# Bucket sums of sorted messages placed beside the scatters, in four parts

## What was changed

The edges are cut into four parts of 13 rounds. Within each part the messages are sorted by bucket by themselves, every bucket padded to a multiple of 256 rows (512 before), so that a block of 512 rows has two halves with a bucket each: 312 blocks, with two additions each. From round 14 on each filter round also takes six blocks of an earlier part: their loads, their matrices of ones and zeros, their products and their additions stand in the same engines' programs between the groups. What is left, from block 228 on, follows the filter rounds.

The softplus' relu moves from VectorE to ScalarE and is written over its own PSUM input, the rows at the edges' places take one PSUM bank instead of two in turn, and the node numbers 0 to 127 stand in the other. The loaded rows move to the buffer `hT`. The addresses of the buckets are loaded two at a time and with no check of their bounds. The clears are of 256 rows: 208 in the first layer and 196 in the second (before: 104 of 512 rows in the second). The sorting in the second layer works in two buffers instead of four.

The core of the diff (left out: the part-wise counts, starts and bases of the buckets, and buffers):

```diff
-CLEARS = STEPS
-TAIL = CLEARS - NB
+SLOTS = 6
+HALF = GROUP // 2
+PARTS = 4
 ROUNDS = GROUPS // UNROLL
 COUNTED = -(-NB // UNROLL)
-assert STEPS == 2 * ROUNDS and CLEARS == 2 * ROUNDS and COUNTED + 2 + 8 < ROUNDS and STEP <= 2 * UNROLL
-SLOTS = 6
-SORTED = -(-(GROUPS + NB) // SLOTS) * SLOTS
-assert CLEARS >= NB + SORTED - GROUPS
-SPARE = SORTED + NB
+PART_ROUNDS, PART_TILES, PART_STEPS = ROUNDS // PARTS, GROUPS * TILES // PARTS, STEPS // PARTS
+FULL_HALVES = PART_TILES // 2
+PART_HALVES = -(-(FULL_HALVES + NB) // (2 * SLOTS)) * 2 * SLOTS
+SUM_ROUNDS = PART_HALVES // (2 * SLOTS)
+HALVES = PARTS * PART_HALVES
+SUMS = HALVES // 2
+SPARE = HALVES
+LAG = PART_ROUNDS + 1
+TAILS, HEADS = PARTS * (PART_HALVES - FULL_HALVES), PARTS * NB
+CLEARS = TAILS + HEADS
...
-        sorted_rows = G[:, :, :].rearrange("p u w -> p (u w)")[:, 0:SLOTS * TILES * ROW].rearrange(
-            "p (u t w) -> p u t w", u=SLOTS, w=ROW)
-        hot128 = M[:, :, 0:TILES * P].rearrange("p s (t n) -> p s t n", n=P)
+        sorted_rows = hT[:, 0:SLOTS * TILES * ROW].rearrange("p (u t w) -> p u t w", u=SLOTS, w=ROW)
+        hot128 = M[:, :, :].rearrange("p s w -> p (s w)")[:, 0:3 * TILES * P].rearrange(
+            "p (s t n) -> p s t n", s=3, n=P)
+        sums_at = [range(0, 1), range(1, 3), range(3, 4), range(4, 6)]
...
+                def load_rows(r, u):
+
+                    g = r * SLOTS + u
+                    if not (isinstance(g, int) and g < SLOTS):
+                        sp.wait_ge(s_seg1, g - SLOTS + 1)
+                    sp.dma_start(sorted_rows[:, u, :, :], sorted_d[bass.ds(g * GROUP, GROUP), :].rearrange(
+                        "(t p) w -> p t w", p=P)).then_inc(s_row[u], 16)
+
+                def scattered(p):
+
+                    for u in range(UNROLL):
+                        sp.wait_ge(s_G[u], (LAYERS * ROUNDS + (p + 1) * PART_ROUNDS) * TILES * 16)
+
+                def filter_loads(i, sums=False):
+                    for u in range(UNROLL):
+                        load_window(LAYERS, i * UNROLL + u, u)
+                        load_rel(i * UNROLL + u + 2, (u + 2) % UNROLL)
+                        load_f(i, u)
+                        if sums:
+                            for k in sums_at[u]:
+                                load_rows(i - LAG, k)
+
                 for u in range(UNROLL):
                     load_f(0, u)
                     load_window(LAYERS, u, u)
                     load_rel(u + 2, (u + 2) % UNROLL)
-                with sp.Fori(1, GROUPS // UNROLL, 1) as i:
-                    for u in range(UNROLL):
-                        load_window(LAYERS, i * UNROLL + u, u)
-                        load_rel(i * UNROLL + u + 2, (u + 2) % UNROLL)
-                        load_f(i, u)
-                load_f(GROUPS // UNROLL, 0)
-
-                def load_rows(i, u):
-
-                    g = i * SLOTS + u
-                    if not (isinstance(g, int) and g < SLOTS):
-                        sp.wait_ge(s_seg1, g - SLOTS + 1)
-                    sp.dma_start(sorted_rows[:, u, :, :], sorted_d[bass.ds(g * GROUP, GROUP), :].rearrange(
-                        "(t p) w -> p t w", p=P)).then_inc(s_row[u], 16)
-
-                for u in range(UNROLL):
-                    sp.wait_ge(s_G[u], (LAYERS + 1) * (GROUPS // UNROLL) * TILES * 16)
+                with sp.Fori(1, LAG, 1) as i:
+                    filter_loads(i)
                 sp.wait_ge(s_clear, 16 * CLEARS)
+                for p in range(PARTS - 1):
+                    scattered(p)
+                    first = LAG + p * PART_ROUNDS
+                    if p == 0:
+                        filter_loads(first, sums=True)
+                        first += 1
+                    with sp.Fori(first, min(LAG + (p + 1) * PART_ROUNDS, ROUNDS), 1) as i:
+                        filter_loads(i, sums=True)
+                load_f(ROUNDS, 0)
                 for u in range(SLOTS):
-                    load_rows(0, u)
-                with sp.Fori(1, SORTED // SLOTS, 1) as i:
+                    load_rows(ROUNDS - LAG, u)
+                scattered(PARTS - 1)
+                with sp.Fori(ROUNDS - LAG + 1, PARTS * SUM_ROUNDS, 1) as r:
                     for u in range(SLOTS):
-                        load_rows(i, u)
+                        load_rows(r, u)
...
-            def clear_part(n):
-
-                to = act.value_load(zero_list[0:1, bass.ds(n, 1)], min_val=0, max_val=SPARE + NB - 1)
-                act.dma_start(sorted_d[bass.ds(to * GROUP, GROUP), :].rearrange("(t p) w -> p t w", p=P),
-                              zero_rows.unsqueeze(1).to_broadcast([P, TILES, ROW])).then_inc(s_clear, 16)
-
-            def edge_round(l, i, first=False):
+            def clear(half):
+
+                act.dma_start(sorted_d[bass.ds(half * HALF, HALF), :].rearrange("(t p) w -> p t w", p=P),
+                              zero_rows.unsqueeze(1).to_broadcast([P, TILES // 2, ROW])).then_inc(s_clear, 16)
+
+            def edge_round(l, i, p=0, first=False, heads=True):
                 for u in range(UNROLL):
-                    edge_step(l, i * UNROLL + u, u)
+                    g = i * UNROLL + u
+                    edge_step(l, g, u)
+                    if l == 0:
+                        clear(g + p * (PART_HALVES - PART_ROUNDS * UNROLL) + FULL_HALVES)
                     if l == 1 and u % 2 == 0:
                         copy_prefix(2 * i + u // 2, u // 2, first)
-                    if l == 1 and u % 2 == 1:
-                        clear_part(2 * i + u // 2)
+                    if l == 1 and heads:
+                        clear(act.value_load(zero_list[0:1, bass.ds(g, 1)], min_val=0, max_val=SPARE + NB - 1))
...
+                act.activation(PX[:, s, :], PX[:, s, :], ACT.Relu, bias=bf1_col[:, 0:1]).then_inc(s_q, 1)
...
-                    act.activation(xj_b[:, u % 2, :], PO[:, u % 2, :], ACT.Copy).then_inc(s_xj, 1)
+                    act.activation(xj_b[:, u % 2, :], PO[:, 0, :], ACT.Copy).then_inc(s_xj, 1)
...
+                    pe.wait_ge(s_xj, g)
                 if not (isinstance(g, int) and g < 2):
-                    pe.wait_ge(s_xj, g - 1)
                     pe.wait_ge(s_prod, g - 1)
                 for j in range(TILES):
-                    mm = pe.matmul(PO[:, u % 2, j * D:(j + 1) * D], hotT[:, u % 2, j * P:(j + 1) * P],
+                    mm = pe.matmul(PO[:, 0, j * D:(j + 1) * D], hotT[:, u % 2, j * P:(j + 1) * P],
...
+            def sum_sorted(r, u):
+
+                g = r * SLOTS + u
+                pe.wait_ge(s_hot128, g + 1)
+                if not (isinstance(g, int) and g < 2):
+                    pe.wait_ge(s_acc1, g - 1)
+                for j in range(TILES):
+                    mm = pe.matmul(PT[:, u % 2, j // 2 * P:(j // 2 + 1) * P], sorted_rows[:, u, j, 0:D],
+                                   hot128[:, u % 3, j, :], start=(j % 2 == 0), stop=(j % 2 == 1))
+                mm.then_inc(s_seg1, 1)
+
+            def filter_round(i, r=None, first=False):
                 for u in range(UNROLL):
                     filter_step(i, u)
+                    if r is not None and not (first and u == 0):
+                        for k in sums_at[u - 1]:
+                            sum_sorted(r if u else r - 1, k)
+
+            hidden(0, 0, 0, 0)
+            filter_round(0)
+            with pe.Fori(1, LAG, 1) as i:
+                filter_round(i)
+            filter_round(LAG, 0, first=True)
+            with pe.Fori(LAG + 1, ROUNDS, 1) as i:
+                filter_round(i, i - LAG)
+            for k in sums_at[UNROLL - 1]:
+                sum_sorted(ROUNDS - LAG - 1, k)
+            with pe.Fori(ROUNDS - LAG, PARTS * SUM_ROUNDS, 1) as r:
+                for u in range(SLOTS):
+                    sum_sorted(r, u)
...
             def shifted_softplus(c, s):
 
-                dve.wait_ge(s_abs, c + 1)
-                if not (isinstance(c, int) and c < 1):
-                    dve.wait_ge(s_sp, c)
-                dve.tensor_scalar(q_b, PX[:, s, :], bf1_col[:, 0:1], 0.0, ALU.add, ALU.max).then_inc(s_q, 1)
                 dve.wait_ge(s_q, c + 1)
                 dve.wait_ge(s_ln, c + 1)
                 if not (isinstance(c, int) and c < 2):
                     dve.wait_ge(s_Y, c - 1)
-                dve.scalar_tensor_tensor(out=sp_b[:, s, :], in0=q_b, scalar=-LOG2, in1=l_b,
+                dve.scalar_tensor_tensor(out=sp_b[:, s, :], in0=PX[:, s, :], scalar=-LOG2, in1=l_b,
...
+            def hot_nodes(r, u):
+                g = r * SLOTS + u
+                dve.wait_ge(s_row[u], 16 * (r + 1))
+                if not (isinstance(g, int) and g < 3):
+                    dve.wait_ge(s_seg1, g - 2)
+                dve.tensor_tensor(out=hot128[:, u % 3, :, :],
+                                  in0=PO[:, 1, 0:P].unsqueeze(1).to_broadcast([P, TILES, P]),
                                   in1=sorted_rows[:, u, :, D:ROW].to_broadcast([P, TILES, P]),
```

(163 more changed lines are left out.)

89 lines of the change are left out of this document (29 added, 60 removed).

## What the kernel has to compute

```python
# first network, three layers
m = mlp(concat([h[dst], h[src] - h[dst]]), phi_w1, phi_b1, phi_w2, phi_b2)
agg = segment_sum(m, dst, num_segments=n) / deg
h = relu(mlp(agg, psi_w1, psi_b1, psi_w2, psi_b2)) + h       # third layer: no relu, no h
x = layernorm(x + h)

# second network; ssp(t) = softplus(t) - log 2
h = x @ W_in2f
Wij = (ssp(edge_attr_20 @ W_f1 + b_f1) @ W_f2 + b_f2) * edge_weight[:, None]
agg = segment_sum(h[dst] * Wij, src, num_segments=n_atoms)
x = layernorm(x + ssp(agg @ W_o1 + b_o1) @ W_o2 + b_o2)
```

## Baseline

| | before |
|---|---|
| median time | 5136.39 us |
| the profiled execution's own time | 5130.53 us |
| its span in the trace | 5128.5 us |
| TensorE (PE) busy | 4527.6 us, 88% |
| GpSimd (POOL) busy | 3347.1 us, 65% |
| VectorE (DVE) busy | 2721.2 us, 53% |
| ScalarE (ACT) busy | 1390.0 us, 27% |
| shares of the chain that ended last | POOL 30%, issue 24%, PE 20%, DMA 11%, DVE 9% |

### Its profile

The page is one execution under the profiler, slowest core; times in us unless marked ns, Lnnn a source line. Parts: engine busy times, 40 slices in busy tenths (PEclk is TensorE's granted clock), DMA queues, the critical chain, the costliest instruction groups (busy, mean ns, idle before and its releaser), DMA issues.

```text
span 5128.5 us, 90587 instructions
## 1 busy us (share of the span) xinstructions
PE 4527.6 (88%) x21741; PEld 3637.2 (71%) x21741; DVE 2721.2 (53%) x6299; ACT 1390.0 (27%) x1895; POOL 3347.1 (65%) x3531
## 2 busy tenths in 40 slices
PE   6999999989799999999789889888698989897995
PEld 5788888875788888886677777776455555554884
DVE  5554434436455555556444444445655555555777
ACT  2222222214222222223222222221344444443002
POOL 5777777763777777774677777774377777777000
PEclk7555555559555555557655555556855555555997
DMA  6555555543666666664555555553333333333883
GB/s 231 143 143 144 144 143 143 143 126 139 165 170 169 168 170 168 170 167 133 150 143 144 143 144 144 143 144 88 93 93 92 92 94 92 92 93 90 231 230 84
DMA packets 647114, 717.53 MB, mean 140 GB/s; under 512 B 116264, under 2 KB 548423, under 8 KB 646811
## 3 DMA queue, kind: packets, MB, share of 16 engines
q0 software_dynamic: 146432, 382.32, 26.7%
q1 hardware_dynamic: 445724, 307.22, 23.9%
q10 hardware_dynamic: 54912, 27.48, 2.0%
HBM read 573.69 MB, written 142.98 MB: 140 GB/s over the span
## 4 chain that ended last, share of the span: by engine, by line
POOL 30%; issue 24%; PE 20%; DMA 11%; DVE 9%; ACT 3%; DVEq 2%; POOLq 1%; SPq 0%; ACTq 0%
POOL G L636 27%; DMA G<-B_table,idx 8%; PE PO L899 5%; PE PX L1057 4%; PE PX L1129 4%; PE PX L1108 3%; DMA sorted_messages<-G,idx 2%; POOL sorted_messages L639 2%; DVE agg L1685 1%; DVE M L1372 1%; PE PO L1100 1%; PE PX L1104 1%; DVE agg L1690 1%; DVE M L1741 1%; ACT M L716 1%
## 5 line engine op out<-in xcount | busy, mean ns | idle before, releaser
L636 POOL DMA_INDIRECT G<-B_table,idx x2496 | 2372.1, 950 | 771.6 <-issue 732.0
L899 PEld LDWEIGHTS PO<-hot,M 128*128 128x128 f32 x9984 | 2182.6, 331 | 533.3 <-ACT M L716 354.2
L899 PE MATMUL PO<-hot,M 128*128 128x42 f32 x9984 | 2248.8, 418 | 296.1 <-ACT M L716 292.4
L1372 DVE TENSOR_TENSOR M<-PX,G 128x1024 f32<-128x1024 f32 x624 | 763.9, 1224 | 1565.6 <-DMA G<-B_table,idx 1536.5
L716 ACT ACTIVATE M<-M 128x1024 f32<-128x1024 f32 x624 | 659.6, 1057 | 2428.0 <-DVE M L1372 2424.1
L639 POOL DMA_INDIRECT sorted_messages<-G,idx x832 | 798.2, 959 | 270.3 <-issue 223.2
L917 PE MATMUL PX<-A,hotT 126*128 126x256 bf16 x2496 | 648.0, 415 | 24.4 <-issue 10.4
L1057 PE MATMUL PX<-agg,wf 20*128 20x512 f32 x418 | 412.2, 1084 | 12.3 <-DMA agg<-in_fT 12.3
L1108 PEld LDWEIGHTS PX<-wf,agg 128*128 128x128 f32 x1664 | 392.0, 324 | 17.1
L917 PEld LDWEIGHTS PX<-A,hotT 126*128 126x128 bf16 x2496 | 330.5, 152 | 103.2 <-issue 26.5
L1108 PE MATMUL PX<-wf,agg 128*128 128x128 f32 x1664 | 389.0, 413 | 0.0
(11 more groups left out here) (208 smaller groups left out, 3366.7 us busy)
## 6 DMA issues: line engine op xcount, KB each, us to landing
rel<-relative_targets SPq DMA_DIRECT2D x834, 126.0 KB
G<-sorted_messages SPq DMA_DIRECT2D x258, 258.0 KB, 3.4
G<-B_table,idx POOLq DMA_INDIRECT x2496
A<-A_table SPq DMA_DIRECT2D x624, 63.0 KB
sorted_messages<-inv ACTq DMA_DIRECT2D x104, 258.0 KB
B_table<-M SPq DMA_DIRECT2D x78, 256.0 KB, 2.4
A_table<-A3st SPq DMA_DIRECT2D x52, 384.0 KB, 2.6
sorted_messages<-G,idx POOLq DMA_INDIRECT x832
```

The source lines that it names most:

```text
L636: pool.indirect_dma_start(out=G[:, u, j * H:(j + 1) * H], out_offset=None, in_=B_d[l][:, :], in_offset=at).then_inc(s_G[u], 16)
L899: mm = pe.matmul(PO[:, s, h * WIN:(h + 1) * WIN], M[:, s, j * H + h * P:j * H + (h + 1) * P], hot[:, u4, j, :], start=(j == 0), stop=(j == ...
L1372: dve.tensor_tensor(out=M[:, u % 2, :], in0=PX[:, 2 * (u % 2):2 * (u % 2) + 2, :].rearrange("p b f -> p (b f)"), in1=G[:, u, :], op=ALU.ad ...
```

## Expected

GpSimd's scatters were taken to bound the filter stage (about 1,045 us) and TensorE the summing stage (about 295 us). From 5136 us, saving 173 and giving back 53 made 5016 us, range 4945 to 5110.

## On the chip

Change in run time: -3.1%.

The changed kernel took 4977.79 us (median of four, 4975.83 to 4979.17) against 5136.29 us: ratio 0.9691, 95% interval 0.9679 to 0.9702. The profiled execution has a span of 4977.4 us, 151.1 us less than before.

The account below looks back on a forecast made before the run.

Parts of the forecast that it names:

- The summing stage before: Stage after the filter stage in the kernel before: 258 sums at 1.14 us each, bound by TensorE, about 295 us.
- The 84 blocks left behind the scatters: Sums remaining after the filter rounds: 1.45 us each with VectorE's comparing, additions and gaps, 122 us.
- the saving of 173 us: Summing stage: the old 295 us less 122 us for the 84 sums left behind.
- What comes back in the filter rounds: Last 152 filter groups, each gaining 1.5 sums: an allowed 0.35 us a group, 53 us added.
- the prediction's 3.4 and 2.3 us: TensorE per filter group at full clock: twelve added matmuls 3.4 us, the old ones 2.3 us, nearly fitting.
- TensorE gets the full clock for most of the time: Filter rounds with sums: the fuller TensorE was expected to get the summing stage's clock, against a granted 0.53 before.
- The case against: Filter rounds: TensorE stays at the low clock, groups take 9.6 us, 700 us return, about 5660 us; slower given 0.12.
- The rest of the kernel unchanged: Outside filter and summing stages: no time term; clears move twice as many bytes but off the path.

## Afterwards

### Why the prediction was right, and where its terms were off

The prediction said 5016 us, range 4945 to 5110; the kernel took 4977.79 us against 5136.29. The main cause is the one it named: 228 of the 312 blocks of sorted messages are summed while GpSimd scatters, and cost the scatters almost nothing. From the last scatter to the last block it takes 130.3 us in place of 301.8. With all blocks put back behind the scatters, and everything else of the change kept, the kernel took 5343.27 us (one run), 365 us more.

- **The summing stage before, put at 295 us.** Measured from the first to the last matmul of the blocks: 295.5 us. Right.
- **The 84 blocks left behind the scatters, put at 1.45 us each, 122 us.** They took 130.3 us from the last scatter, about 1.57 us a block. VectorE's order makes this pace, as was said: it was 0.75 busy and TensorE 0.72, and with a check of the bucket addresses added to VectorE's program each of these blocks took 0.50 us more. Its gaps were a little wider than allowed. That the saving of 173 us came out at 171.5 is partly luck: these 8 us were nearly made up by the 6.3 us between the last scatter and the first block of the kernel before (4734.3 to 4740.6), which the sum did not have.
- **What comes back in the filter rounds, put at 53 us.** This is the step that was mis-sized: 3.1 us came back, 1053.6 us of scatters in place of 1050.5. The 53 us were an allowance of 0.35 us a group, for waits in VectorE's order and for a TensorE whose work "nearly fits". VectorE still waited 67.7 of 600 us for ScalarE and for landed scatters, so the sums went into time that it had. The room is small: with the relu back on VectorE (0.74 us a group) the scatters lasted 24.8 us longer and the kernel took 4999.05 us. TensorE's work was overpriced by a misreading: twelve more matmuls a group were put at 3.4 us, by the mean duration of one (288 ns), but they overlap. In the kernel before 700 of them keep TensorE busy for 94.39 us, 0.135 us each, so twelve add about 1.6 us, an estimate from that row. With the sums TensorE was busy for 174.35 of 200 us, 4.4 us of a group of 5.06, where the prediction's 3.4 and 2.3 us make 5.7.
- **TensorE gets the full clock for most of the time.** Right for the rounds with sums, and it is the sums that bring it: the granted clock was 0.62 in filter rounds without sums and 0.95 to 0.97 in those with them. With only one column of one matmul left of each block beside the scatters, the clock was 0.53 to 0.60 and the time the same, 4976.51 us. The case against, TensorE staying at 1.2 GHz and a time of about 5660 us, did not come about. Its price had the same misreading: it took 413 ns for a matmul (at a granted clock of 0.53), but 1664 of those kept TensorE busy for 389.0 us, 0.23 us each, so twelve are about 2.8 us and not 5.0 (an estimate from that row). The Trainium skill (TensorE: Matmul & The Clock Gate, Part 1) says that the throttled clock is the default and activity releases it; the trace agrees, 0.62 before the sums start and 0.95 after.
- **The rest of the kernel unchanged.** The sum had no term for the stages ahead, and the clears were called off the path. The first scatter came 13.3 us later. Of these, 7.7 us lie between the first and the last gather of the second layer (1054.5 us in place of 1046.8) and 1.9 us in the first layer. In the second layer the gathers' idle time did not change (257.4 us) and the gathers took 802.3 us in place of 794.6. One that began 0.05 us into an operation of the sorting ended 0.82 us after it, so the trace points to the sorting's new order on VectorE. No run changed the sorting or the clears alone, so the cause of these 7.7 us is not shown.
- **What the prediction did not price.** It charged nothing for the places of operands and for the checks of addresses. With the node numbers read from SBUF the scatters lasted 31.1 us longer (5015.07 us). With the addresses checked each block behind the scatters took 0.50 us more, and the kernel 5019.76 us. So the overlap alone does not give the whole gain: at the changed kernel's pace it would be about 32 us smaller without the first (from the ratios, 0.9754 - 0.9691) and 42 us smaller without the second.

The sum of what was measured: -171.5 + 3.1 + 13.3 + 4.0 (what follows the last block) = -151.1 us in the profiled executions, against the predicted -120.

### What to carry to other kernels

When one engine's fixed pace sets a stage, work of a later stage can go beside it for as long as every other engine keeps idle time in its own order; count what the fullest one has left in waits (here 11% of VectorE's time, 0.57 us a group), since 0.74 us a group more was already too much. The work left behind should then be trimmed by its own pace, which may be another engine's: here VectorE's, where a check of 0.50 us in each block was worth 42 us. And beside scatters of GpSimd, VectorE's long operations are better given one operand in PSUM, where a scatter can begin while they run.

### What the runs showed of the hardware that was not expected

VectorE held GpSimd up through SBUF. A comparison with both operands in SBUF took no longer than with one in PSUM (683 and 681 ns), but scatters beside it took up to 2.01 us in place of 0.96, and the two that were followed, each begun about 0.2 us into a comparison, ended 0.83 us after the comparisons did. The relu's follower with two SBUF operands did the same: 1002 ns a scatter, and 960 ns when one of its operands was moved to PSUM. The Trainium skill (SBUF — State Buffer, Who interferes with whom) says that a VectorE instruction with two SBUF inputs contends with a GpSimd instruction that reads SBUF; these runs agree, if what the scatter reads there is its list of places, which the traces don't show.

Only the scatter's beginning seems to need it: one that began 0.15 us ahead of a comparison took its usual 0.96 us. So two SBUF operands alone do not decide. The kernel before had such an operation in every group too, and its scatters took 959 ns on average; one that began 0.02 us after it took 0.96 us.

The longer scatters cost time only where nothing else was slower: 31.1 us where VectorE still had waits left, and nothing that can be measured where VectorE set the pace itself (ratios 0.9729 and 0.9725, with scatters of 1002 and of 960 ns).
